# Cached keys of the second attention: transposed page copies through DRAM in place of transposes on TensorE, and their low part on GpSimd

**Profile.** The page is one execution under the profiler, slowest core; times in us unless marked ns, Lnnn a source line. Parts: engine busy times, 40 slices in busy tenths (PEclk is TensorE's granted clock), DMA queues, the critical chain, the costliest instruction groups (busy, mean ns, idle before and its releaser), DMA issues.

```text
span 1530.1 us, 30679 instructions
## 1 busy us (share of the span) xinstructions
PE 1469.4 (96%) x8584; PEld 1262.7 (83%) x8584; DVE 1081.6 (71%) x2939; ACT 822.4 (54%) x2477; POOL 841.4 (55%) x1317
## 2 busy tenths in 40 slices
PE   4799999997999999999999999999999999999999
PEld 3477888886888888888888888888888888888877
DVE  4767667655677777777777777777777777777752
ACT  1445666744555555555555555555555555555531
POOL 2111111124766777677676766776776767667720
PEclk8769899868999999999999999999999999999999
DMA  3323110122222232222222212222222222132123
GB/s 146 106 67 123 53 49 29 43 70 69 70 63 57 60 82 61 62 63 77 57 65 67 64 56 66 78 61 62 62 77 57 65 67 63 56 79 59 40 43 96
DMA packets 89547, 102.95 MB, mean 67 GB/s; under 512 B 24475, under 2 KB 65820, under 8 KB 88100
## 3 DMA queue, kind: packets, MB, share of 16 engines
q1 hardware_dynamic: 89380, 101.00, 23.1%
HBM read 93.58 MB, written 7.34 MB: 66 GB/s over the span
## 4 chain that ended last, share of the span: by engine, by line
PE 71%; POOL 5%; DVE 4%; issue 2%; ACT 1%; POOLq 0%; DVEq 0%; ACTq 0%
PE pair L1406 5%; PE bank L1431 5%; PE pair L1407 5%; PE pair L1408 5%; PE bank L1418 4%; PE bank L1433 4%; PE bank L1355 4%; PE bank L1354 4%; PE bank L1432 4%; PE bank L1356 4%; PE pair L1210 3%; PE pair L1212 3%; PE pair L1211 3%; PE bank L1212 2%; PE bank L1211 2%
## 5 line engine op out<-in xcount | busy, mean ns | idle before, releaser
L518 POOL TENSOR_TENSOR prob<-prob,inv 128x640 f32<-128x640 f32 x256 | 315.4, 1254 | 67.7 <-DVE inv L822 60.5
L1090 ACT ACTIVATE prob<-prob,nm 128x640 f32<-128x640 f32 x256 | 212.8, 831 | 175.3 <-DVE nm L813 175.3
L813 DVE CUSTOM_DVE_ANT_0 prob<-pair,key_mask,q_nscale 128x640 f32<-128x640 f32 x256 | 225.4, 883 | 37.8 <-PE pair L1408 35.2
L1097 ACT ACTIVATE PT_h<-bank 128x512 fp32r<-128x512 f32 x214 | 125.4, 597 | 123.3 <-PE bank L1418 123.1
L1406 PE MATMUL pair<-KT_h,QT_h 128*128 128x320 f32 x512 | 159.6, 312 | 1.6 <-DVE xT_l L730 1.6
L1407 PE MATMUL pair<-KT_l,QT_h 128*128 128x320 f32 x512 | 159.2, 311 | 0.0
L1408 PE MATMUL pair<-KT_h,QT_l 128*128 128x320 f32 x512 | 159.1, 311 | 0.0
L827 DVE TENSOR_TENSOR PT_l<-bank,PT_h 128x512 fp32r<-128x512 f32 x214 | 143.5, 684 | 2.3 <-ACT PT_h L1097 1.8
L468 POOL TENSOR_TENSOR lw_l<-lw_raw,lw_h 128x2048 fp32r<-128x2048 f32 x7 | 32.6, 4660 | 204.5 <-DVE lw_h L628 204.5
L747 DVE TENSOR_TENSOR VN_l<-bank,VN_h 128x128 fp32r<-128x128 f32 x64 | 18.7, 292 | 172.1 <-ACT VN_h L1069 172.1
L1431 PE MATMUL bank<-PT_h,V_h 128*128 128x512 f32 x256 | 124.2, 485 | 5.2 <-DVE PT_l L827 3.4
(11 more groups left out here) (210 smaller groups left out, 4339.0 us busy)
## 6 DMA issues: line engine op xcount, KB each, us to landing
kv<-in_kv_cache SPq DMA_DIRECT2D x1024, 32.0 KB, 1.7
tabs<-tabs_dram SPq DMA_DIRECT2D x64, 256.0 KB, 3.5
wst<-in_w_qkv SPq DMA_DIRECT2D x32, 384.0 KB, 3.4
lw_raw<-in_lora_w SPq DMA_DIRECT2D x8, 1024.0 KB, 5.0
wost<-in_w_o SPq DMA_DIRECT2D x32, 256.0 KB, 3.2
xr<-in_x_t SPq DMA_DIRECT2D x8, 256.0 KB, 5.6
x_in<-in_x SPq DMA_DIRECT2D x8, 256.0 KB, 3.2
tabs_dram<-acc SPq DMA_DIRECT2D x4, 512.0 KB, 3.5
```

The source lines that it names most:

```text
L518: e.tensor_tensor(prob[:, h, :], prob[:, h, :], inv2[:, h:h + 1].broadcast_to([P, KEYS]), ALU.mult)\
L813: e.tensor_tensor_reduce(out=prob[:, h, :].rearrange("p (a k) -> p a k", a=2), in0=pair[h % 2][:, :, 0:KEYS // 2], in1=key_mask[:, b, :].r ...
L1090: e.activation(prob[:, h, :], prob[:, h, :], ACT.Exp, bias=nm2[:, h:h + 1], scale=-1.0, accum_out=sum2[:, h:h + 1]).then_inc(ev("ac_exp2"), 1)
```

**Timings so far.**

| part of the page | value |
|---|---|
| TensorE (PE) busy | 1469.4 us, 96% |
| TensorE weight loads (PEld) | 1262.7 us, 83% |
| VectorE (DVE) | 1081.6 us, 71% |
| ScalarE (ACT) | 822.4 us, 54% |
| GpSimd (POOL) | 841.4 us, 55% |
| DMA queue q1 | 89380 packets, 101.00 MB, 23.1% of 16 engines |
| weight load of the scores (L1406) | x512, mean 189 ns |
| low part of the cached keys (L790, VectorE) | x64, median 683 ns |
| low part of the cached values (L513, GpSimd) | x64, mean 1296 ns |
| page loads `kv<-in_kv_cache` | x1024, 32.0 KB each |

**Computes.**

```python
x = x + attn(x @ weight[itok_B_3_7])
# second layer, per sequence b
q = rope(rmsnorm(x @ Wq)); k = rope(rmsnorm(x @ Wk)); v = x @ Wv
kc = k_cache[block_table].reshape(b, 512, 8, 128)     # 16 pages of 32 keys each
vc = v_cache[block_table].reshape(b, 512, 8, 128)
k_all = concat([kc, k]); v_all = concat([vc, v])
scores = einsum('bqhd,bkhd->bhqk', q, k_all) * SCALE  # masked by cache_seqlens
o = einsum('bhqk,bkhd->bqhd', softmax(scores), v_all)
x = x + ffn(o @ Wo)
```

**Change tried.** The caches come as two inputs, the keys with each page and head stored as 128 features by 32 tokens. During the first layer the pages of each sequence are copied from DRAM to a DRAM tensor (`gather_keys`, 16 copies for each of 8 sequences). In the loop one load fetches a group's 128x512 transposed keys from it, in runs of 32 floats; the values are still loaded page by page. The transposes on TensorE are gone; ScalarE takes the high part from SBUF, and the low part moves from VectorE to GpSimd, behind the last Newton step.

```diff
+        kg_dram = nc.dram_tensor("kg_dram", [B, KV2, PAGES_ROW, HD2 * PAGE], F32, kind="Internal").ap()
-        kv = [sb(f"kv{k}", [P, CACHED // P, 2 * HD2]) for k in range(2)]
+        kv = [sb(f"kv{k}", [P, 2, CACHED]) for k in range(2)]
+        kT_in = [t[:, 0, :] for t in kv]
+        v_in = [t[:, 1, :].rearrange("p (c d) -> p c d", c=CACHED // P) for t in kv]
...
-                since(e, "pe_tk", i - 1)
+                since(e, "ac_kt", i - 1)
+                since(e, "po_kt", i - 1)
                 since(e, "po_vl", i - 1)
+                e.wait_ge(ev(f"st_kg{b}"), 16 * PAGES_ROW)
+                e.dma_start(kT_in[i % 2].rearrange("p (k t) -> p k t", t=PAGE),
+                            kg_dram[b, g, :, :].rearrange("k (d t) -> d k t", t=PAGE)).then_inc(ev(f"ld_kT{i % 2}"), 16)
                 for k in range(PAGES_ROW):
...
-                    e.dma_start(kv[i % 2][PAGE * j:PAGE * (j + 1), c, :],
-                                I["kv_cache"][g, bass.ds(page, 1), :, :].rearrange("a p n -> (a p) n"))\
+                    e.dma_start(v_in[i % 2][PAGE * j:PAGE * (j + 1), c, :],
+                                I["v_cache"][g, bass.ds(page, 1), :, :].rearrange("a p n -> (a p) n"))\
...
+            def gather_keys(b):
...
+                for k in range(PAGES_ROW):
+                    page = e.snap(page_regs[k], min_val=0, max_val=PAGES - 1)
+                    e.dma_start(kg_dram[b, :, k, :], I["k_cache"][bass.ds(page, 1), :, :].rearrange("a g n -> (a g) n"))\
+                        .then_inc(ev(f"st_kg{b}"), 16)
...
+                if n >= 10 and (n - 10) % 6 == 0 and (n - 10) // 6 < B:
+                    gather_keys((n - 10) // 6)
@@ gpsimd @@
+            def cached_kT_low(i):
+                e.wait_ge(ev("ac_kt"), i + 1)
+                since(e, "pe_s2", 4 * i)
+                e.tensor_tensor(KT_l[:, 0:CACHED], kT_in[i % 2], f32(KT_h[:, 0:CACHED]), ALU.subtract)\
+                    .then_inc(ev("po_kt"), 1)
...
                     newton(i + 1, (1, 2))
+                    cached_kT_low(i + 1)
                 for piece in split_in[i]:
                     split_weight(*piece)
@@ vector @@
-                if nxt:
-                    cached_kT_low(i + 1)
@@ scalar @@
             def cached_kT_high(i):
-                e.wait_ge(ev("pe_tk"), i + 1)
+                e.wait_ge(ev(f"ld_kT{i % 2}"), 16 * (i // 2 + 1))
                 since(e, "pe_s2", 4 * i)
-                e.activation(KT_h[:, 0:CACHED], b0, ACT.Copy).then_inc(ev("ac_kt"), 1)
+                e.activation(KT_h[:, 0:CACHED], kT_in[i % 2], ACT.Copy).then_inc(ev("ac_kt"), 1)
@@ tensor @@
-            def cached_kT(i):
...
-                for c in range(CACHED // P):
-                    last = e.transpose(b0[:, P * c:P * (c + 1)], kv[i % 2][:, c, 0:HD2], ident[:, :])
-                last.then_inc(ev("pe_tk"), 1)
...
             def scores2(i, h):
                 if h == 0:
                     e.wait_ge(ev("dv_qt"), i + 1)
-                    e.wait_ge(ev("dv_kt"), i + 1)
+                    e.wait_ge(ev("po_kt"), i + 1)
...
                     for part in range(3):
                         proj(i + 1, part)
-                    cached_kT(i + 1)
```

More of the change, by code:

```diff
@@ L335, in load_cache @@
                     j, c = k % (P // PAGE), k // (P // PAGE)
-                    e.dma_start(kv[i % 2][PAGE * j:PAGE * (j + 1), c, :],
-                                I["kv_cache"][g, bass.ds(page, 1), :, :].rearrange("a p n -> (a p) n"))\
+                    e.dma_start(v_in[i % 2][PAGE * j:PAGE * (j + 1), c, :],
+                                I["v_cache"][g, bass.ds(page, 1), :, :].rearrange("a p n -> (a p) n"))\
                         .then_inc(ev(f"ld_kv{i % 2}"), 16)
+            def gather_keys(b):
+                if b == 0:
+                    e.wait_ge(ev("ld_pages"), 16)
+                e.load(page_regs, page_ids[0:1, PAGES_ROW * b:PAGES_ROW * (b + 1)])
+                for k in range(PAGES_ROW):
+                    page = e.snap(page_regs[k], min_val=0, max_val=PAGES - 1)
+                    e.dma_start(kg_dram[b, :, k, :], I["k_cache"][bass.ds(page, 1), :, :].rearrange("a g n -> (a g) n"))\
+                        .then_inc(ev(f"st_kg{b}"), 16)
             def load_weight(g, c, kind):
@@ L512, in split_v @@
                 e.wait_ge(ev("dv_vh"), i + 1)
-                e.tensor_tensor(V_l[:, :, :], kv[i % 2][:, :, HD2:], f32(V_h[:, :, :]), ALU.subtract)\
+                e.tensor_tensor(V_l[:, :, :], v_in[i % 2], f32(V_h[:, :, :]), ALU.subtract)\
                     .then_inc(ev("po_vl"), 1)
+            def cached_kT_low(i):
[3 more added lines that the diff above has]
+                    .then_inc(ev("po_kt"), 1)
             def norm2(i, h):
@@ L548, in pool_program @@
             all_turns_emptied(e)
+            cached_kT_low(0)
             split_v(0)
@@ L786, in scale_k @@
                                 op0=ALU.mult).then_inc(ev("dv_k_scale"), 1)
-            def cached_kT_low(i):
-                e.wait_ge(ev("ac_kt"), i + 1)
-                e.tensor_tensor(KT_l[:, 0:CACHED], b0, f32(KT_h[:, 0:CACHED]), ALU.subtract).then_inc(ev("dv_kt"), 1)
             def q2T_low(i):
@@ L803, in v_high @@
                 since(e, "pe_pv", KC * i - 1)
-                e.tensor_copy(V_h[:, :, :], kv[i % 2][:, :, HD2:]).then_inc(ev("dv_vh"), 1)
+                e.tensor_copy(V_h[:, :, :], v_in[i % 2]).then_inc(ev("dv_vh"), 1)
             def max2(i, h):
@@ L926, in vector_program @@
                 if n == STEPS + 6:
-                    cached_kT_low(0)
                     scale_k(0)
@@ L1548, in tensor_program @@
                 if n == STEPS + 6:
-                    cached_kT(0)
                     new_kT(0)
@@ L1626 @@
     w_o2 = a["L0_cond2_Wo"].reshape(D, KV2, R2, HD2).transpose(1, 3, 2, 0)
-    kv_cache = np.concatenate([a["L0_cond2_k_cache"], a["L0_cond2_v_cache"]], axis=-1)
     arrays = {
@@ L1640 @@
         "k_norm_w": a["L0_cond2_k_norm_w"],
-        "kv_cache": kv_cache.transpose(2, 0, 1, 3),
+        "k_cache": a["L0_cond2_k_cache"].transpose(0, 2, 3, 1).reshape(PAGES, KV2, HD2 * PAGE),
+        "v_cache": a["L0_cond2_v_cache"].transpose(2, 0, 1, 3),
         "gate_t": a["L0_ffn_gate"].T,
```

**Outcome.** The edit cost 1.4% of the run time.

With the change the kernel took 1560.11 us, the median of 4 runs (1553.41 to 1561.03), against 1536.15 us for the kernel before beside it: 1.0144 times as long (95% interval 1.0095 to 1.0193). The profiled execution took 1561.03 us.

A forecast was written before the change was run, and what follows sets the result against it. TensorE looked like the bound, but a second path through GpSimd also set the pace; an added 0.3 us a group cost about 19 us over 63 groups, 1533 + 19 = 1552; predicted 1551 us, range 1531 to 1568.

The forecast's parts named there:

- a second path: Second layer: next group's projection, ScalarE squares, VectorE rotation, GpSimd rotation and Newton steps, key scale, new key's transpose, scores set the pace too.
- the four transposes: On TensorE in each second-layer group: 0.44 us, off the second path; 28 us over 63 groups only were TensorE alone the bound.
- The step in between: At the new key's transpose: TensorE already waits 0.25 us a group, so work taken from it before the scores only lengthens its wait.
- The wait of the scores: Scores wait for GpSimd's low part of the keys, ready at about 1023.97; an estimated 0.3 us a group, about 19 us.
- what moves back on GpSimd falls into its idle time: On GpSimd behind the keys' low part: the low parts of the weight and the values move 1.3 us later into idle time.
- The loads: Strided key loads, and copies in DRAM during the first layer: should stay hidden; named as a risk upwards.
- a colder start of the scores: At the scores on TensorE: named, with the loads and copies, as the risk upwards; no size given.

**Why the prediction was right, and where it was not.**

**The main cause.** GpSimd's low part of the cached keys, behind its last Newton step, made the loop longer. After the change 63 groups took 1136.7 us, before it 1108.8. With that subtraction left out they took 1111.8, and with it moved ahead of the Newton steps, into a wait of GpSimd, 1114.8, at 1.0025 (0.9991 to 1.0058) of the time before. So it accounts, where it stands, for 22 to 25 of the 28 us: the scores waited for it, and it pushed a later piece into a copy of VectorE.

**The transposes were not worth their time.** The prediction held that a second path runs beside TensorE, and that the four transposes, 0.44 us a group, do not lie on it. That was right. Without them, and with no low part taken in the loop, the groups were 17.50 to 17.63 us, as long as before (17.51 on average). The step in between was misread, though: the 0.25 us a group at the new key's transpose, told as TensorE waiting, were ScalarE waiting for that transpose; TensorE itself had waited only 5.7 us there in 16 groups. The freed time turned up earlier, at the queries' transposes: there TensorE waited 30.3 us after the change, against 4.3 before, for GpSimd's rotation of the queries. The trace before held the sign of it: in all 64 groups the weight load of those transposes started 0.115 us after the rotation's end, just as it did after the change.

**The wait of the scores was there.** Forecast were 0.3 us a group, since the keys' low part would end just where the scores start, and 19 us in all. After the change TensorE waited 23.5 us for it in 62 groups, and 3.7 in the first, where it waited 3.8 without the subtraction, too. Against the loop without the subtraction, the groups without a projection-weight piece grew from 17.50 to 17.72 us, 0.22 each: less than forecast, some 14 us in 63 groups.

**A step failed: that what moves back on GpSimd falls into its idle time.** The weight's low part moved 1.3 us later on GpSimd, and VectorE's copy of the values then had to wait for it: 1.63 us in place of 0.42 in the 28 groups with a 128x768 piece. The first maximum came late, and the third head's scores waited 15.4 us for it in all. With the values' low part ahead of the weight piece the copy took 0.42 us again and those groups fell from 18.22 to 17.82 us. So 28 groups paid 0.4 us more, some 11 us, that the sum did not hold. This is read from the traces: the loop of that run was only 7.6 us shorter, since its last three groups grew by 4 in all, and its time, 1.0155 of before, was not measurably below the change's 1.0144. The Trainium skill, "SBUF — State Buffer", section "Who interferes with whom", says that GpSimd shares a pair of SBUF ports with VectorE, and that a VectorE copy or tensor-scalar in a two-port mode and a GpSimd instruction exclude each other for the whole instruction. The trace agrees, though no view shows the mode: copies of 0.42 us became 1.63, each ending 0.28 us after GpSimd's piece, and, with one Newton step less, scalings of 0.29 us became 1.54, each ending 0.08 us after it, while subtractions that read one operand from PSUM kept their 0.68 us.

**The sum.** Against the loop without the subtraction, the 28 groups with a 128x768 piece grew by 16.2 us (17.63 to 18.22 in most), the other 35 by 8.6 (0.22 in most, 1.4 in one of the first): 24.9 us. 3 us more separate that loop from the one before, and no run explains them. The forecast was 1551 us, 18 above the time before; the interval puts the growth at 15 to 30 us. The direction and the path were right; one term, the collision, was missing. That the total came near owes something to luck: the wait of the scores was put at 19 us and cost some 14, which made up for a part of the missing 11.

**The loads** stayed hidden, as forecast. Between 500 and 1300 us the DMA engines were busy 26% of the time against 24% before, and no wait for a load is listed ahead of the operations that read the loaded keys. As for the other risk that was named, a colder start of the scores: the granted clock was 1.00 in that stretch in both traces, the upper of its two levels.

**What bounds the loop.** With one Newton step left out and the collision avoided, the groups without low part and transposes fell to 17.2 us, from 17.50 to 17.63 with all steps. The step lies on the pace-setting path. But it is 1.2 us long and brought only 0.3 to 0.4, so something else holds the groups at 17.2 us; TensorE waited 34.8 us for the rotation ahead of that step even then, and whether that is the cause stays open.

**What to carry to other kernels.**

Work taken from the busiest engine is worth only what its next wait leaves. Look in the trace for the instruction behind the freed stretch and for the time at which its other input is ready: here GpSimd's rotation ended 0.31 us before the transposes behind it started, and after the change, with TensorE waiting, the same hand-over still took 0.15. So of 0.44 us of freed time hardly more than 0.16 could come back at once, and in the loop, where the next rotation hangs on the same chain, nothing did.

Before work goes to an engine with much idle time, find the place in its list: behind the last link of a chain it costs its full length less the slack there (here 1.29 us of work cost 0.22 us a group), and a few instructions earlier, in a wait, nothing that could be measured here. And draw what then moves back beside the other engine's short copies.

**What the runs showed of the hardware.**

A VectorE copy or scaling between SBUF tiles can stand behind a whole GpSimd instruction, and the record shows it as a longer instruction, not as idle time: 0.42 to 1.63 us, and 0.29 to 1.54. Each of the 60 lengthened copies of the changed kernel ended 0.28 us after GpSimd's piece, and with one Newton step less each of the 60 lengthened scalings 0.08 us after it. So leaving out GpSimd work can make a kernel slower: one Newton step less put its next large piece ahead of a small scaling, and the kernel before took 1.0226 times as long (1.0181 to 1.0271). In the changed kernel without the low part, making the piece wait for the scaling took the time from 1.0305 of that before to 0.9929.

The key load in 128-byte runs landed in a median of 3.6 us for 256 KB, beside 3.5 for a table of the same size in 2 KB rows. That is one profile, and no run timed the load alone. The columns are tiles, operation, count, KB each and us to landing.

```profile
tabs<-tabs_dram SPq DMA_DIRECT2D x64, 256.0 KB, 3.5
kv<-kg_dram SPq DMA_DIRECT2D x64, 256.0 KB, 3.6
```
